# Causal attention: the shift's split moves to GpSimd and its copy to ScalarE

## The chip, the cores and the metric

The kernel runs on one core of a Trainium2 chip. Its five engines run their own instruction streams and meet through semaphores: TensorE (PE, matmuls; PEld is its weight loading), VectorE (DVE), ScalarE (ACT), GpSimd (POOL) and SyncE (SP, which here issues DMA transfers). The metric is device time in microseconds, the median of several runs.

## The reference, cut to what matters

The program normalises `x` (4 sequences of 1024 tokens, 256 channels), runs a causal attention of 16 heads of 16 channels on it, runs a two-layer windowed-attention network on the same normalised input, and joins the two. The change touches the causal attention alone:

```python
xn = _layernorm(x, axis=-1)
Q, K, V = (proj(W_q), proj(W_k), proj(W_v))          # b, 16 heads, 1024, 16
scores = jnp.einsum('bhqd,bhkd->bhqk', Q, K) * DK ** (-0.5)
scores = jnp.where(causal, scores, -jnp.inf)
attn = jax.nn.softmax(scores, axis=-1)
out = jnp.einsum('bhqk,bhkd->bhqd', attn, V)
...
x = x + s * g          # s: causal attention, g: silu of the other branch
```

## The kernel before

A first phase projects Q, K, V, and writes each of Q and K as three bf16 parts. Then `phase_causal` goes through 16 *head groups* (`ITERS`: 4 sequences by 4 groups of 4 heads). For a softmax each query needs the maximum of its scores beforehand, so every head group is handled twice, one group ahead of itself.

*First pass, the maxima.* PE multiplies queries by keys into one of three PSUM banks, the *ring* `ca_pR` (L565); DVE reduces a bank to a maximum per query, stored negated in `ca_mx` (L704 where the causal mask is added, L708 elsewhere). There are 48 such jobs (`NJ`) per group. When all are done, DVE takes the smaller of two halves (`ca_nm`, L714), casts it to bf16 (L716), and subtracts the cast from it for the low part (L718). Both parts lie in `ca_nms`. This is the *split*. PE transposes the parts through a ring bank (L577), DVE copies the 8 by 1024 bf16 values out to `ca_shift` (L723), and SP issues two DMAs (L523) that place them as two extra rows under the queries in `ca_qs`. Since the keys have ones in these rows, the second pass's matmul subtracts the maximum by itself.

*Second pass.* It has 12 steps per group (`STEPS`): in each, PE computes the transposed scores of four heads in two pairs (`ca_pS`, L589), ACT takes the exponential of each pair (`ca_pr`, L675), POOL cuts the blocks on the diagonal (L503, in steps 0 to 3 and 8 to 11), and PE adds the weighted values (`ca_pO`, L610), four heads side by side, one step late. After half a group ACT copies `ca_pO` out (L686), PE turns it (L618), DVE divides (L729, L732) and SP stores it.

The two passes interleave by a written plan: `plan` spreads the next group's maxima over the 12 steps (`PER`), nine *early* jobs of the group after that over steps 9 to 11 (`EARLY`), the shift at step 9 behind four early jobs, and `PLACES` says how many jobs stand before and after each step's two score pairs. Maxima, shift and outputs all take ring banks in that order, job by job. `ring_full` counts what PE has filled, `ring_free` what DVE has emptied. For the last but one group there are no early jobs, and the shift is the only job of step 9. SP's queue holds, per group, the loads of the group two ahead, two stores and the shift.

The second pass of a group cannot start before its shift rows have landed: `pe.wait_ge(shifted[u], ...)`.

Of the kernel before, what the change touches and what calls it, by code (L numbers as in the profile page):

```python
# [8 lines left out]

# [24 lines left out]
GH = 4  # L34
# [338 lines left out]
def phase_causal(nc, K, W, X, QKP, VA, AO, wqkv, qk_scales):  # L373
# [14 lines left out]
    SHIFT_STEP = 9  # L388
    OUT_STEP = 5
# [32 lines left out]

    def span(k):

        half, j = STEPS[k]
        q0 = max(half * HALF, j * P)
        return q0, (half + 1) * HALF - q0

    with ExitStack() as c:
# [26 lines left out]
        ring_full, ring_free = sem("ca_ring_full"), sem("ca_ring_free")  # L456
# [5 lines left out]
        by_dve = [ring_full, ring_free, min_done, hi_done, split_done, rec_done]  # L462
# [10 lines left out]
        @block.gpsimd  # L473
        def _(pool):
            for u in range(SLOTS):
                pool.memset(ks[SHIFT_ROW:SROWS, u, :, :], 1.0).then_inc(ones, 1)
                pool.wait_ge(ones, ONE + u + 1)
            heads = va[:, :, :, :].rearrange("p u t (h w) -> p (u t h) w", w=VW)
            pool.memset(heads[:, :, CD + 1:VW], 0.0).then_inc(va_preset, 1)
            pool.memset(heads[:, :, CD:CD + 1], 1.0).then_inc(va_preset, 1)  # L480

            def spread(u, it):

                pool.wait_ge(loaded[u % SLOTS], ONE + (it + 1 + u // SLOTS) * LOADS * 16)
                pool.sem_inc(K.passed, 1)
                pool.tensor_copy(va[:, u % SLOTS].rearrange("p t (h w) -> p t h w", w=VW)[:, :, :, 0:CD],
                                 vin[:, u % SLOTS].rearrange("p t (h d) -> p t h d", d=CD)).then_inc(va_ready, 1)

            spread(0, 0)

            def step(n, u, it, started, more):
                for i, k in enumerate(DIAGONAL):
                    if i == SPREAD_AT and more:
                        spread(u + 1, it)
                    if i == len(DIAGONAL) // 2 and 0 <= n - SPLIT_AT < 3:
                        split_qkv(pool, W, 0, n - SPLIT_AT)
                    elif i == len(DIAGONAL) // 2 and 0 <= n - TABLE_AT < TPB // 2:
                        scale_tables(pool, K, W, 0, scales, n - TABLE_AT)
                    for pair in range(2):
                        p = pr[:, k % 2, pair, :, 0:P]  # L500
                        pool.wait_ge(p_ready, ONE + 2 + n * 2 * NSTEP + 2 * k + pair + 1)
                        pool.sem_inc(K.passed, 1)
                        pool.affine_select(out=p, in_=p, compare_op=ALU.is_ge, fill=0.0, base=0,  # L503
                                           pattern=[[0, 2], [1, P]], channel_multiplier=-1).then_inc(cut, 1)

            run(pool, lambda: None, step)

        @block.sync
        def _(sp):
# [9 lines left out]
            def place_shift(u, jobs):  # L519

                sp.wait_ge(ring_free, ONE + RING + jobs)
# [4 lines left out]
            def store(n, half, jobs):  # L526
                sp.wait_ge(ring_free, ONE + RING + jobs)
# [3 lines left out]
            def first():  # L531
# [5 lines left out]
                place_shift(0, NJ + 1)  # L537

            def step(n, u, it, started, more):
# [4 lines left out]
                for job, kind, half in sum(at, []):  # L544
                    if kind == "out":
                        store(n - half, half, n * RJ + job + 1)
                    elif kind == "shift":
                        place_shift((u + 1) % SLOTS, n * RJ + job + 1)
            run(sp, first, step)
            store(ITERS - 1, 1, (ITERS - 1) * RJ + NJ + 3)  # L550

        @block.tensor
        def _(pe):
            def ring(job, n):

                pe.wait_ge(ring_free, ONE + n * RJ + job + 1)
# [110 lines left out]
        def _(act):  # L667
            def step(n, u, it, started, more):
                for k in range(NSTEP):
                    q0, w = span(k)  # L670
                    for pair in range(2):
# [4 lines left out]
                                       scale=CS).then_inc(p_ready, 1)  # L676
                    if k == 0 and started:
# [12 lines left out]
            run(act, lambda: None, step)  # L690
# [3 lines left out]
        def _(dve):  # L694
# [16 lines left out]
            def split(n, jobs_before):  # L711

                dve.wait_ge(ring_free, ONE + RING + jobs_before)
                dve.tensor_tensor(nm[:, :, :], mx[:, :, :, 0], mx[:, :, :, 1], ALU.min).then_inc(min_done, 1)  # L714
                dve.wait_ge(min_done, ONE + n + 1)
                dve.tensor_copy(nms[:, :, 0], nm[:, :, :]).then_inc(hi_done, 1)  # L716
                dve.wait_ge(hi_done, ONE + n + 1)
                dve.tensor_tensor(nms[:, :, 1], nm[:, :, :], nms[:, :, 0], ALU.subtract).then_inc(split_done, 1)  # L718

            def take_shift(job):  # L720
                jb, m = job
                dve.wait_ge(ring_full, ONE + m * RJ + jb + 1)
                dve.tensor_copy(shift[:, :], pR[jb % RING][0:2 * GH, :].bitcast(BF16)).then_inc(ring_free, 1)  # L723
# [12 lines left out]
            def first():  # L736
                for idx in range(NJ):
                    take_max(idx, (idx, 0))
                split(0, NJ)
                take_shift((NJ, 0))  # L740
# [3 lines left out]
            def step(n, u, it, started, more):  # L744
                at, _ = plan(started, more)
                for job, kind, which in sum(at, []):
                    if kind == "early":
                        take_max(which, (job, n))
                    elif kind == "max":
                        take_max(which, (job, n))  # L750
                        if which == NJ - 1:
                            split(n + 1, n * RJ + job + 1)
                    elif kind == "shift":

                        dve.wait_ge(shifted[u], ONE + (it + 1) * 2 * 16)
                        take_shift((job, n))
                    else:
                        take_out(n - which, which, (job, n))

            dve.sem_inc(ring_free, RING)  # L760
# [1349 lines left out]
```

## Time and profile before

| | us |
|---|---|
| median of 3 runs | 1919.55 (1918.88 to 1920.72) |
| the profiled execution | 1915.72 |
| its span, first to last instruction | 1913.6 |
| PE busy | 1816.2 (95%) |
| DVE busy | 1462.9 (76%) |
| ACT busy | 1211.3 (63%) |
| POOL busy | 1000.4 (52%) |

The causal phase's second passes run from 133.76 us to about 614 us of the span. Busy time of PE is modelled and includes the drain of a product while the next one streams, so it is an upper bound. An idle time in brackets stands before the instruction that it delayed, with the instruction that ended it.

### The profile page before, as it was taken

The page shows a single profiled execution, that of the slowest core. Times are in us where ns is not written, and L with a number is a line of the kernel's source. Part 1 is how long each engine was busy: PE and PEld are TensorE (multiplying, and loading weights), DVE is VectorE, ACT ScalarE, POOL GpSimd, SP SyncE. Part 2 cuts the span into 40 slices and gives each one's busy share as a digit, 9 for nine tenths or more (in the row PEclk, how much of TensorE's full clock was granted, in tenths as well). Part 3 has the DMA queues.
Part 4 walks back from the last instruction along what each step waited for, and adds up shares of the span by engine and source line. Part 5 has one row for each costly group of instructions (what it writes and reads, how often), then busy time and mean ns, then how long its engine had stood idle before and what let it go on. Part 6 is the DMA issues. An engine that isn't in the chain of part 4 may idle for free. (4 is left out here: it accounts for less than half of the span.)

```text
span 1913.6 us, 37326 instructions
## 1 busy us (share of the span) xinstructions
PE 1816.2 (95%) x12768; PEld 1298.9 (68%) x12768; DVE 1462.9 (76%) x4115; ACT 1211.3 (63%) x2537; POOL 1000.4 (52%) x807
## 2 busy tenths in 40 slices
PE   7979999999998899999997999989999999889998
PEld 6723333333333788888886888868888888778998
DVE  6678888888882899999997544379999999854543
ACT  4606666666666777777776544358777877655553
POOL 5532223223122778777873444367787778444343
PEclk9959999999999999999998999999999999899999
DMA  8983646455430000100022331100000100242222
GB/s 283 306 145 48 79 57 86 65 73 76 60 48 23 15 29 22 29 29 29 22 58 56 104 114 52 34 30 29 29 24 27 29 29 25 65 126 76 79 78 88
DMA packets 142456, 128.10 MB, mean 67 GB/s; under 512 B 31106, under 2 KB 124734, under 8 KB 142014
## 3 DMA queue, kind: packets, MB, share of 16 engines
q1 hardware_dynamic: 141214, 124.68, 28.4%
q8 instruction: 104, 1.70, 0.4%
q10 hardware_dynamic: 1056, 1.05, 0.2%
q14 instruction: 82, 0.67, 0.1%
HBM read 83.46 MB, written 41.96 MB: 66 GB/s over the span
## 5 line engine op out<-in xcount | busy, mean ns | idle before, releaser
L675 ACT ACTIVATE ca_pr<-ca_pS 128x1024 f32<-128x1024 f32 (+3 forms) x384 | 296.5, 811 | 204.9 <-PE ca_pS L589 163.9
L503 POOL TENSOR_SCALAR_AFFINE_SELECT ca_pr<-ca_pr 128x256 f32<-128x256 f32 x256 | 103.2, 406 | 367.5 <-ACT ca_pr L675 363.1
L704 DVE CUSTOM_DVE_ANT_0 ca_masked<-ca_pR,ca_later 128x256 f32<-128x256 f32 (+3 forms) x512 | 235.6, 485 | 44.7 <-PE ca_pR L565 41.6
L565 PE MATMUL ca_pR<-ca_ks,ca_qs 96*128 96x512 bf16 (+3 forms) x768 | 219.5, 344 | 6.8 <-DVEq L760 3.1
L589 PE MATMUL ca_pS<-ca_qs,ca_ks 98*128 98x512 bf16 (+3 forms) x768 | 183.8, 330 | 12.4 <-issue 6.7
L708 DVE TENSOR_REDUCE ca_mx<-ca_pR 128x1 f32<-128x512 f32 x256 | 175.7, 686 | 25.0 <-PE ca_pR L565 23.2
L565 PEld LDWEIGHTS ca_pR<-ca_ks,ca_qs 96*128 96x128 bf16 x768 | 70.5, 97 | 161.7 <-DVE ca_mx L704 90.1
L941 POOL TENSOR_TENSOR wb_tsn<-wb_qk,base 128x512 f32<-128x512 f32 x62 | 136.5, 2223 | 69.0 <-DVE wb_pn L1156 67.6
L941 POOL TENSOR_TENSOR w_tsn<-w_qk,base 128x512 f32<-128x512 f32 x62 | 136.5, 2222 | 69.0 <-DVE w_pn L1156 67.6
L610 PE MATMUL ca_pO<-ca_pr,ca_va 128*32 128x512 f32 (+3 forms) x1536 | 164.5, 500 | 1.6 <-POOL ca_pr L503 0.8
L1012 ACT ACTIVATE w_pe<-w_sm,w_nmax 128x256 f32<-128x256 f32 (+1 forms) x256 | 123.3, 483 | 67.0 <-DVE w_nmax L1146 66.8
L1012 ACT ACTIVATE wb_pe<-wb_sm,wb_nmax 128x256 f32<-128x256 f32 (+1 forms) x256 | 123.2, 483 | 66.3 <-DVE wb_nmax L1146 66.3
L589 PEld LDWEIGHTS ca_pS<-ca_qs,ca_ks 98*128 98x128 bf16 x768 | 62.2, 98 | 114.5 <-ACT ca_pr L675 66.8
L1156 DVE TENSOR_SCALAR wb_pn<-wb_pe,wb_rsum 128x256 f32<-128x256 f32 (+1 forms) x256 | 97.1, 441 | 2.3
L1156 DVE TENSOR_SCALAR w_pn<-w_pe,w_rsum 128x256 f32<-128x256 f32 (+1 forms) x256 | 96.6, 439 | 2.3
L1146 DVE CUSTOM_DVE_ANT_0 w_sm<-w_pS,masks 128x256 f32<-128x256 f32 (+1 forms) x256 | 88.7, 403 | 9.5 <-PE w_pS L1380 9.3
L1146 DVE CUSTOM_DVE_ANT_0 wb_sm<-wb_pS,masks 128x256 f32<-128x256 f32 (+1 forms) x256 | 88.6, 403 | 9.0 <-PE wb_pS L1380 9.0
L949 POOL TENSOR_TENSOR wb_rs<-wb_ssc,mhalf 128x16 f32<-128x16 f32 x32 | 94.0, 2938 | 2.7
L949 POOL TENSOR_TENSOR w_rs<-w_ssc,mhalf 128x16 f32<-128x16 f32 x32 | 93.9, 2934 | 2.7
L1561 POOL TENSOR_TENSOR f_alo<-f_af,f_ahi 128x512 fp32r<-128x512 f32 x40 | 53.3, 1332 | 54.1 <-ACT f_ahi L1624 54.1
L1561 POOL TENSOR_TENSOR fb_alo<-fb_af,fb_ahi 128x512 fp32r<-128x512 f32 x40 | 53.2, 1330 | 52.9 <-ACT fb_ahi L1624 52.9
L1704 DVE SCALAR_TENSOR_TENSOR fb_af<-fb_pH,fb_b1a,fb_gl 128x512 f32<-128x512 f32 x40 | 30.0, 750 | 63.0 <-ACT fb_gl L1621 58.4
(297 smaller groups left out, 5396.3 us busy)
## 6 DMA issues: line engine op xcount, KB each, us to landing
QKP<-p_parts SPq DMA_DIRECT2D x32, 384.0 KB, 3.6
ca_qs<-QKP SPq DMA_DIRECT2D x96, 128.0 KB, 6.5
ca_ks<-QKP SPq DMA_DIRECT2D x96, 128.0 KB, 7.2
w_xt<-X SPq DMA_DIRECT2D x64, 128.0 KB, 2.2
X<-w_x SPq DMA_DIRECT2D x64, 128.0 KB, 1.7
f_hh<-X SPq DMA_DIRECT2D x32, 256.0 KB, 6.0
X<-p_xn SPq DMA_DIRECT2D x8, 512.0 KB, 4.8
VA<-p_vst SPq DMA_DIRECT2D x8, 512.0 KB, 4.7
```

Source lines behind the costliest of these rows:

```text
L565: pe.matmul(bank[:, 0:w], qs[0:SHIFT_ROW, u, h, i * P:(i + 1) * P], ks[0:SHIFT_ROW, u, h, k0:k0 + w], start=True, stop=True).then_inc(ring ...
L589: ins = pe.matmul(pS[:, pair, hh, 0:w], ks[:, u, h, j * P:(j + 1) * P], qs[:, u, h, q0:q0 + w], start=True, stop=True)
L610: ins = pe.matmul(pO[h * VW:(h + 1) * VW, o:o + w], va[:, u, j, h * VW:(h + 1) * VW], pr[:, k % 2, h // 2, h % 2, 0:w], start=j == 0, stop ...
L675: act.activation(pr[:, k % 2, pair, :, 0:w], pS[:, pair, :, 0:w], ACT.Exp, scale=CS).then_inc(p_ready, 1)
L704: dve.tensor_tensor_reduce(masked[:, jb % RING, 0:w], pR[jb % RING][:, 0:w], later[:, 512 - w:512], -1.0, BIG, ALU.add, ALU.min, mx[:, i, ...
L708: dve.tensor_reduce(mx[:, i, h, ch:ch + 1], pR[jb % RING][:, 0:w], AX.X, ALU.max, negate=True).then_inc(ring_free, 1)
L941: pool.tensor_tensor(*sines(w, j, z), ALU.mult).then_inc(S["ts_ready"], 1)
L949: pool.tensor_tensor(rs[:, j % 2], ssc[:, :], K.mhalf[:, :], ALU.pow).then_inc(S["rs_ready"], 1)
L1012: ins = act.activation(pe_[:, h, 0:keys], sm[:, n, 0:keys], ACT.Exp, bias=nmax[:, n:n + 1], scale=-1.0, accum_out=sums[:, h:h + 1])
L1146: ins = dve.tensor_tensor_reduce(sm[:, n, 0:keys], pS[:, n // 2, n % 2, 0:keys], masks[:, j % 2, 0:keys], -1.0, BIG, ALU.add, ALU.min, nma ...
L1156: ins = dve.tensor_scalar(pn[:, h, 0:keys], pe_[:, h, 0:keys], rsum[:, h:h + 1], None, ALU.mult)
L1561: pool.tensor_tensor(alo[:, j, ch], af[:, ch % 2], ahi[:, j, ch].bitcast(F32), ALU.subtract)\
```

## The change

- The cast and the subtraction of the split leave DVE for POOL, which does them behind the two cuts of step 8 (`SPLIT_STEP`), and for the first group at the start. DVE keeps the minimum (`least`), and waits before it until the last split has read `ca_nm`, and before the first early maximum until the minimum has read `ca_mx`.
- The copy of the turned shift leaves DVE for ACT, which does it behind the two exponentials of step 9.
- A ring bank is now freed by DVE (`ring_free`) or, for the shift, by ACT (`ring_copied`). `freed_by` says for each job which of the two counters to wait for and up to what count. The start value of three on `ring_free` is gone; PE simply doesn't wait for its first three banks.

```diff
+    SPLIT_STEP = 8
...
+    def kinds(n):
+
+        if n < 0:
+            return ["max"] * NJ + ["shift"] + ["max"] * NEARLY
+        at, _ = plan(n > 0, min(ITERS - 1 - n, 2))
+        return [{"early": "max"}.get(kind, kind) for _, kind, _ in sum(at, [])]
+
+    KINDS = sum([kinds(n) for n in range(-1, ITERS)], []) + ["out"]
+    FREED = [0] + list(itertools.accumulate(kind != "shift" for kind in KINDS))
+
+    def freed_by(job, n):
+
+        g = n * RJ + job
+        if KINDS[g] != "shift":
+            return ring_free, ONE + FREED[g + 1]
+        return ring_copied, ONE + g + 1 - FREED[g + 1]
...
         def _(pool):
+            def split(n):
+
+                pool.wait_ge(min_done, ONE + n + 1)
+                pool.tensor_copy(nms[:, :, 0], nm[:, :, :]).then_inc(hi_done, 1)
+                pool.wait_ge(hi_done, ONE + n + 1)
+                pool.tensor_tensor(nms[:, :, 1], nm[:, :, :], nms[:, :, 0], ALU.subtract).then_inc(split_done, 1)
...
+                    if k == SPLIT_STEP and more:
+                        split(n + 1)
-            run(pool, lambda: None, step)
+            run(pool, lambda: split(0), step)
...
-            def place_shift(u, jobs):
-                sp.wait_ge(ring_free, ONE + RING + jobs)
+            def place_shift(u, job, n):
+                sp.wait_ge(*freed_by(job, n))
...
             def ring(job, n):
-                pe.wait_ge(ring_free, ONE + n * RJ + job + 1)
+                if n * RJ + job >= RING:
+                    pe.wait_ge(*freed_by(job - RING, n))
                 return pR[job % RING]
...
         def _(act):
+            def take_shift(job):
+                jb, m = job
+                act.wait_ge(ring_full, ONE + m * RJ + jb + 1)
+                act.activation(shift[:, :], pR[jb % RING][0:2 * GH, :].bitcast(BF16), ACT.Copy).then_inc(ring_copied, 1)
...
+                    for job, kind, which in at[k]:
+                        if kind == "shift":
+                            act.wait_ge(shifted[u], ONE + (it + 1) * 2 * 16)
+                            take_shift((job, n))
...
-            def split(n, jobs_before):
-
-                dve.wait_ge(ring_free, ONE + RING + jobs_before)
+            def least(n, job):
+
+                dve.wait_ge(*freed_by(*job))
+                dve.wait_ge(split_done, ONE + n)
                 dve.tensor_tensor(nm[:, :, :], mx[:, :, :, 0], mx[:, :, :, 1], ALU.min).then_inc(min_done, 1)
-                dve.wait_ge(min_done, ONE + n + 1)
-                dve.tensor_copy(nms[:, :, 0], nm[:, :, :]).then_inc(hi_done, 1)
-                dve.wait_ge(hi_done, ONE + n + 1)
-                dve.tensor_tensor(nms[:, :, 1], nm[:, :, :], nms[:, :, 0], ALU.subtract).then_inc(split_done, 1)
-
-            def take_shift(job):
-                jb, m = job
-                dve.wait_ge(ring_full, ONE + m * RJ + jb + 1)
-                dve.tensor_copy(shift[:, :], pR[jb % RING][0:2 * GH, :].bitcast(BF16)).then_inc(ring_free, 1)
...
                     if kind == "early":
+                        if which == 0:
+                            dve.wait_ge(min_done, ONE + n + 2)
                         take_max(which, (job, n))
```

VectorE's instructions around the end of a group's maxima, before. The rows named ISA are the masked maxima and the reading of their accumulators:

```order
L714 TENSOR_TENSOR ca_nm<-ca_mx 128x32
L716 CAST ca_nms<-ca_nm 128x8x4
L718 TENSOR_TENSOR ca_nms<-ca_nm,ca_nms 128x8x4
L708 TENSOR_REDUCE ca_mx<-ca_pR 128x1
L704 ISA ca_masked,ca_mx<-ca_pR,ca_later 128x512
L704 ISA ca_mx 128x1
L708 TENSOR_REDUCE ca_mx<-ca_pR 128x1
L704 ISA ca_masked,ca_mx<-ca_pR,ca_later 128x512
L704 ISA ca_mx 128x1
L723 COPY ca_shift<-ca_pR 8x1024
L708 TENSOR_REDUCE ca_mx<-ca_pR 128x1
```

The same place in the changed program:

```order
L754 TENSOR_TENSOR ca_nm<-ca_mx 128x32
L747 TENSOR_REDUCE ca_mx<-ca_pR 128x1
L743 ISA ca_masked,ca_mx<-ca_pR,ca_later 128x512
L743 ISA ca_mx 128x1
L747 TENSOR_REDUCE ca_mx<-ca_pR 128x1
L743 ISA ca_masked,ca_mx<-ca_pR,ca_later 128x512
L743 ISA ca_mx 128x1
L747 TENSOR_REDUCE ca_mx<-ca_pR 128x1
```

Three of DVE's instructions are gone there: cast, subtraction, and the copy between the fourth and the fifth early maximum.

ScalarE from step 4 of the first group to its end, before (the widths 384, 256 and 128 are steps 9, 10 and 11):

```order
L675 ACTIVATE ca_pr<-ca_pS 128x1024 x8
L675 ACTIVATE ca_pr<-ca_pS 128x2x384 x2
L675 ACTIVATE ca_pr<-ca_pS 128x2x256 x2
L675 ACTIVATE ca_pr<-ca_pS 128x2x128 x2
L675 ACTIVATE ca_pr<-ca_pS 128x1024 x2
```

And in the changed program:

```order
L710 ACTIVATE ca_pr<-ca_pS 128x1024 x8
L710 ACTIVATE ca_pr<-ca_pS 128x2x384 x2
L700 ACTIVATE ca_shift<-ca_pR 8x1024
L710 ACTIVATE ca_pr<-ca_pS 128x2x256 x2
L710 ACTIVATE ca_pr<-ca_pS 128x2x128 x2
L710 ACTIVATE ca_pr<-ca_pS 128x1024 x2
```

The copy of the shift now stands between the exponentials of step 9 and those of step 10.

GpSimd in the changed program, from the start of the causal phase to the end of the second group's cuts of step 8 (before, its list is the same without the rows that write `ca_nms`):

```order
L513 CAST ca_nms<-ca_nm 128x8x4
L515 TENSOR_TENSOR ca_nms<-ca_nm,ca_nms 128x8x4
L529 AFFINE_SELECT ca_pr<-ca_pr 128x2x128 x4
L505 COPY ca_va<-ca_vin 128x32x16
L529 AFFINE_SELECT ca_pr<-ca_pr 128x2x128 x6
L513 CAST ca_nms<-ca_nm 128x8x4
L515 TENSOR_TENSOR ca_nms<-ca_nm,ca_nms 128x8x4
L529 AFFINE_SELECT ca_pr<-ca_pr 128x2x128 x10
L505 COPY ca_va<-ca_vin 128x32x16
L529 AFFINE_SELECT ca_pr<-ca_pr 128x2x128 x6
```

The two new rows stand behind the tenth cut of a group, the second of step 8. TensorE's and SyncE's instructions stand in the same order as before.

## Rows read from the trace of the kernel before

**Rows 1.** Windows: start:end, length, busy PE, PEld, DVE, ACT, POOL; clock, DMA, GB/s

```profile
195.00:225.00 30.00, 29.39 (x209) 10.74 (x207) 26.19 (x87) 19.27 (x27) 6.88 (x18) 1.00 0.55 71
```

**Rows 2.** Waits from 134 to 614 us: total, times, longest

```profile
PEld ca_pR L565 <- DVE ca_mx L704: 79.3, 179, 0.9
...
PEld ca_pS L589 <- DMA ca_qs<-ca_shift: 8.9, 14, 0.8
```

**Rows 3.** Timeline of one turn: start, duration, engine, line, operation [idle before]

```profile
309.56 0.20 DVE L714 TENSOR_TENSOR ca_nm<-ca_mx 128x32 f32<-128x32 f32 x1
...
310.65 0.41 POOL L503 TENSOR_SCALAR_AFFINE_SELECT ca_pr<-ca_pr 128x256 f32<-128x256 f32 x1 [0.50 <-ACT ca_pr L675]
310.80 0.69 DVE L708 TENSOR_REDUCE ca_mx<-ca_pR 128x1 f32<-128x512 f32 x1 [0.39 <-PE ca_pR L565]
...
311.56 0.41 POOL L503 TENSOR_SCALAR_AFFINE_SELECT ca_pr<-ca_pr 128x256 f32<-128x256 f32 x1 [0.49 <-ACT ca_pr L675]
...
312.77 0.61 PE L577 MATMUL ca_pR<-identb,ca_nms 128*8 128x128 bf16 x8
...
313.64 0.67 DVE L723 COPY ca_shift<-ca_pR 8x1024 bf16<-8x1024 bf16 x1
313.74 1.29 ACT L675 ACTIVATE ca_pr<-ca_pS 128x512 f32<-128x512 f32 x2 [1.37 <-PE ca_pS L589]
...
314.35 1.22 SPq L523 DMA_DIRECT2D ca_qs<-ca_shift  x2
...
316.09 0.64 PE L610 MATMUL ca_pO<-ca_pr,ca_va 128*32 128x256 f32 x8
...
316.90 0.60 PE L589 MATMUL ca_pS<-ca_qs,ca_ks 98*128 98x512 bf16 x2 [0.18 <-DMA ca_qs<-ca_shift]
...
317.87 0.56 DVE L704 CUSTOM_DVE_ANT_0 ca_masked<-ca_pR,ca_later 128x384 f32<-128x384 f32 x1 [0.32 <-PE ca_pR L565]
```

**Rows 4.** DVE's groups by shape, 134 to 614 us: busy, mean ns

```profile
L723 DVE COPY ca_shift<-ca_pR 8x1024 bf16<-8x1024 bf16 x15 | 10.1, 674 | 0.8 <-PE ca_pR L577 0.8
...
L716 DVE CAST ca_nms<-ca_nm 128x32 bf16<-128x32 f32 x15 | 5.5, 365 | 0.5
```

**Rows 5.** ACT's groups by shape over the whole span

```profile
L675 ACT ACTIVATE ca_pr<-ca_pS 128x1024 f32<-128x1024 f32 x192 | 186.3, 1022 | 134.3 <-PE ca_pS L589 96.1 <-PE ca_pO L610 38.1
...
L675 ACT ACTIVATE ca_pr<-ca_pS 128x512 f32<-128x512 f32 x64 | 37.1, 597 | 37.9 <-PE ca_pS L589 36.6
...
L259 ACT ACTIVATE p_parts<-p_pQ 128x512 bf16<-128x512 f32 x32 | 19.1, 596 | 16.9 <-PE p_pQ L355 9.2 <-DMA QKP<-p_parts 7.7
```

**Rows 6.** POOL's groups by shape over the whole span

```profile
L209 POOL TENSOR_TENSOR p_parts<-p_rest,p_parts 128x512 bf16<-128x512 f32 x32 | 37.2, 1167 | 28.0 <-ACT p_parts L263 27.2 <-DVE p_mv L295 0.7
...
L486 POOL COPY ca_va<-ca_vin 128x512 f32<-128x512 f32 x16 | 9.7, 609 | 0.0
L947 POOL TENSOR_SCALAR wb_ssc<-wb_ss 128x16 f32<-128x16 f32 x32 | 8.3, 260 | 25.6 <-DVE wb_ss L1129 25.6
```

**Rows 7.** Timeline of the turn towards the last group

```profile
581.58 0.19 DVE L718 TENSOR_TENSOR ca_nms<-ca_nm,ca_nms 128x32 bf16<-128x32 f32 x1
...
581.84 0.61 PE L577 MATMUL ca_pR<-identb,ca_nms 128*8 128x128 bf16 x8
582.02 0.41 POOL L503 TENSOR_SCALAR_AFFINE_SELECT ca_pr<-ca_pr 128x256 f32<-128x256 f32 x1 [0.51 <-ACT ca_pr L675]
...
582.38 0.50 PE L589 MATMUL ca_pS<-ca_qs,ca_ks 98*128 98x384 bf16 x2
...
582.92 0.81 ACT L675 ACTIVATE ca_pr<-ca_pS 128x768 f32<-128x768 f32 x1 [0.16 <-PE ca_pS L589]
...
586.61 1.04 PE L589 MATMUL ca_pS<-ca_qs,ca_ks 98*128 98x512 bf16 x4
```

**Rows 8.** Timeline of the first shift

```profile
122.05 0.68 DVE L723 COPY ca_shift<-ca_pR 8x1024 bf16<-8x1024 bf16 x1 [1.11 <-PE ca_pR L577]
...
125.90 1.37 SPq L523 DMA_DIRECT2D ca_qs<-ca_shift  x2
```

More of the change, by code:

```diff
@@ L10 @@
+import itertools
 import numpy as np
@@ L455, in phase_causal @@
         shifted = [sem(f"ca_shifted{i}") for i in range(SLOTS)]
-        ring_full, ring_free = sem("ca_ring_full"), sem("ca_ring_free")
+        ring_full, ring_free, ring_copied = sem("ca_ring_full"), sem("ca_ring_free"), sem("ca_ring_copied")
         min_done, hi_done, split_done = sem("ca_min_done"), sem("ca_hi_done"), sem("ca_split_done")
@@ L461, in phase_causal @@
         att_stored = K.att_stored
-        by_dve = [ring_full, ring_free, min_done, hi_done, split_done, rec_done]
+        by_dve = [ring_full, ring_free, ring_copied, min_done, hi_done, split_done, rec_done]
         ao_t = AO.rearrange("(b f t p) (g c) -> b f g p t c", b=BATCH, f=2, p=P, g=CG)
@@ L524, in place_shift, with store @@
                                  shift[part * GH:(part + 1) * GH, :]).then_inc(shifted[u], 16)
-            def store(n, half, jobs):
-                sp.wait_ge(ring_free, ONE + RING + jobs)
+            def store(n, half, job, m):
+                sp.wait_ge(*freed_by(job, m))
                 sp.dma_start(ao_t[n // CG, half, n % CG], att[:, half].rearrange("p t h d -> p t (h d)"))\
@@ L536, in first @@
                 load_scales(sp, W, 0, scales, qk_scales)
-                place_shift(0, NJ + 1)
+                place_shift(0, NJ, 0)
             def step(n, u, it, started, more):
@@ L545, in step @@
                     if kind == "out":
-                        store(n - half, half, n * RJ + job + 1)
+                        store(n - half, half, job, n)
                     elif kind == "shift":
-                        place_shift((u + 1) % SLOTS, n * RJ + job + 1)
+                        place_shift((u + 1) % SLOTS, job, n)
             run(sp, first, step)
-            store(ITERS - 1, 1, (ITERS - 1) * RJ + NJ + 3)
+            store(ITERS - 1, 1, NJ + 2, ITERS - 1)
         @block.tensor
@@ L667, in _ @@
         def _(act):
+            def take_shift(job):
+                jb, m = job
+                act.wait_ge(ring_full, ONE + m * RJ + jb + 1)
+                act.activation(shift[:, :], pR[jb % RING][0:2 * GH, :].bitcast(BF16), ACT.Copy).then_inc(ring_copied, 1)
             def step(n, u, it, started, more):
+                at, _ = plan(started, more)
                 for k in range(NSTEP):
@@ L689, in _ @@
             act.sem_inc(p_ready, 2)
-            run(act, lambda: None, step)
+            run(act, lambda: take_shift((NJ, 0)), step)
             copy_out(ITERS - 1, 1)
@@ L738, in first @@
                     take_max(idx, (idx, 0))
-                split(0, NJ)
-                take_shift((NJ, 0))
+                least(0, (NJ - 1, 0))
+                dve.wait_ge(min_done, ONE + 1)
                 for idx in range(NEARLY):
@@ L751, in step @@
                         if which == NJ - 1:
[L752 to L757, printed above, removed]
+                            least(n + 1, (job, n))
+                    elif kind == "out":
                         take_out(n - which, which, (job, n))
-            dve.sem_inc(ring_free, RING)
             run(dve, first, step)
```

## The prediction

> **What bounds the kernel now.** I read the windows of the causal phase first, to see which engine is full. In a stretch of 30 us PE is busy for 29.39, DVE for 26.19, ACT for 19.27 and POOL for 6.88, at full clock [rows 1]. So PE sets the pace, and what DVE loses counts only where PE waits for DVE. Then I read the waits. The weight loads wait 79.3 us for the ring that DVE frees, but that is PEld, which loads ahead of a running product: the time is mostly covered by matmuls. One wait stands out by its regularity: 14 times, 8.9 us in all, the first score weights of a head group wait for the DMA that lays the shift rows into the stack of queries [rows 2]. There are 15 places where one group hands over to the next, so all but one end on that DMA.
>
> The timeline of one such turn shows the chain [rows 3]. PE turns the shift from 312.77 to 313.38. DVE is still in an earlier maximum and copies the shift from 313.64 to 314.31. SP issues two transfers from 314.35. PE finishes its last product of the group (begun at 316.09), is idle for 0.18, and starts the next group's scores at 316.90, which is 2.59 after the end of the copy. The period therefore moves with the end of the shift copy: later, and the next group starts later by the same amount; earlier, and PE gains at most its 0.18 of idle time.
>
> DVE is not late at either end of the turn. Before the first early maximum (310.80) it idles 0.39 for PE, and before the first maximum of the next group (317.87) again 0.32 [rows 3].
>
> **DVE's part.** The change takes from DVE, per group, the cast (365 ns), the subtraction (0.19) and the shift copy (674 ns), 1.23 us in all [rows 4, 7]. I cost this gain at nothing: in both places DVE catches up with PE and waits, so time saved before those points only lengthens the 0.39 and the 0.32. The new waits on DVE (for the minimum before the first early maximum, for the last split before the minimum) come where DVE idles anyway, and both events are old by then.
>
> **POOL's part.** POOL now issues cast and subtraction behind the two cuts of step 8. The second of these runs from 310.65 to 311.06 [rows 3]; the minimum is long done. No row has POOL casting 128x32. From below, a 128x16 operation takes 260 ns; from above, the 128x512 subtraction with bf16 output takes 1167; a one-input copy of 128x512 takes 609 [rows 6]. At 32 elements the small row is the nearer, so I take 0.30 each, 0.1 between them for the semaphore and 0.1 for the event to reach PE (DVE's split, ending at 581.77, reached PE in 0.07 [rows 7]). The split is then visible at 311.06 + 0.30 + 0.10 + 0.30 + 0.10 = 311.86. PE asks for it only at 312.77, because it has scores, a weighted product and early maxima in front. The 0.9 us of cover hides the slower engine. Queued behind on POOL is the first cut of step 9, at 311.56 today, pushed by some 0.3; PE needs the second cut of that step as well, which comes later, so nothing follows. If each POOL operation took more than 0.75 us, the cover would be gone.
>
> **ACT's part.** ACT copies the shift behind the two exponentials of step 9 and is idle then: it waits 1.37 us in front of its next exponential at 313.74 [rows 3]. So it starts when PE has turned the shift. PE's scores ended at 582.88 and ACT answered at 582.92 [rows 7]; with 0.04 to 0.11 of delay the copy starts at about 313.45, 0.19 before DVE does today. Its duration has no row: ACT's copies out of PSUM show no 16-bit input. By the number of elements it is the 1024-element row, 1022 ns; from below it is the 512-element row, 597, if ACT could take 16-bit values two at a time; writing bf16 instead of f32 changes nothing there (596) [rows 5]. DVE does move the 1024 16-bit values in 674 ns, against 0.69 for a maximum over 512 32-bit ones [rows 3, 4], so such pairing exists there. Nothing shows it on ACT and I take 1.02. The copy then ends at 314.47 instead of 314.31: 0.16 later (0.11 to 0.22 with the delay and 0.04 on the duration). The DMA starts 0.16 later, and so does the next group.
>
> On this price the Trainium skill speaks against the change. "ScalarE: Activation LUTs", section "What ACT_TABLE_LOAD costs", gives 186 ns plus 0.833 ns per element for fp32 and bf16 alike with immediate scale and bias, which for 1024 elements makes an estimated 1.04 us. By that the turn loses 0.18 instead of 0.16, and 14 turns 2.5 us instead of 2.2; the trace agrees as far as its f32 row of 1022 ns goes [rows 5].
>
> Behind the copy on ACT are the exponentials of step 10, which move from 313.74 to about 314.4. The cuts and the weighted product of step 10 behind them (316.09) move by about 0.1. That is hidden, because PE waits for the DMA anyway; without that cover it would cost the 0.1.
>
> **The last turn.** Towards the last group there are no early maxima. PE asks for the shift immediately: split ends at 581.77, PE starts at 581.84 [rows 7]. Here POOL has no cover. Its second cut of step 8 ends at 582.43, so PE starts at 582.43 + 0.30 + 0.10 + 0.30 + 0.10 = 583.23, 1.39 later. The shift stands in front of the second half of step 9's scores (582.38), so these start at 583.77 and the second exponential (582.92, 0.81 long) ends at 585.12. ACT copies the shift only then, until 586.14; plus 2.59 makes 588.73 for the next scores, against 586.61: 2.1 us. With 0.26 per operation, the smallest POOL row, it is 2.0, with 0.45 it is 2.4.
>
> **The first shift** is free: DVE copies it at 122.05, but SP, busy with issues of weights, issues the transfer at 125.90 [rows 8]. Two POOL operations and an ACT copy fit into those three microseconds. The ring's two counters change which event PE waits for, not how many waits it has.
>
> **Sum.** 14 turns by 0.16 are 2.2, the last turn is 2.1: 4.3 us on the profiled execution's 1915.72 (span 1913.6, 2.1 outside it), 1920.0. The median of the runs lies 3.8 above the profiled execution, so 1919.55 + 4.3 = 1923.9.
>
> **Rivals.** *ACT takes 16-bit values in pairs.* The copy takes 0.60 and ends at 314.05, 0.26 before DVE's; PE gains its idle 0.18, 14 times, 2.5 us. The last turn then costs 585.12 + 0.60 + 2.59 - 586.61 = 1.7. Result: 0.8 us faster, 1918.7, no measurable change. For it speaks that DVE does this; against it, that no ACT row shows it. The Trainium skill has this rule too: "VectorE: DVE Perf Modes", in the section on the TRN2 errata, lists ScalarE out of PSUM at 172 cycles plus elements over an acceleration factor, which would be an estimated 0.57 us at factor two. No run here shows such a factor.
>
> *DVE is the bound after all*, through the ring: this ends on the other side. Then 1.23 us per group come back 15 times, 18.5 us, less 2.1 at the end: 1903.1. For it speak 26.19 of 30 us on DVE and 79.3 us of weight loads that wait for it. It decides if the 0.39 and 0.32 of DVE's idle time were not real slack, that is if PE's matmuls in front of them were themselves late through the ring. Against it: PE's rows are dense there, and the turn ends on a DMA.
>
> *POOL is slow.* If a cast and a subtraction over runs of four elements cost as much as the 512-element row, 1.17 each, the split is visible at 313.60, 0.83 after PE asks. With ACT's 0.16 that is 0.99 in 14 turns, 13.9; the last turn costs 3.8. Together 17.7: 1937.2. For it speaks that POOL's 16-element operations already take 260 ns, against it that twice the elements hardly take four times as long.
>
> **Chances.** Forecast 0.70, with its own range 1923.1 to 1925.1 (3.5 to 5.5 us: 14 times 0.11 or 0.22, plus 2.0 or 2.4). ACT in pairs 0.08, DVE the bound 0.10, POOL slow 0.12. A change under 0.2%, 3.8 us, can't be told from none by this measurement. The forecast lies just above that, so 0.44 of its 0.70 count as slower and 0.26 as no change. Slower: 0.44 + 0.12 = 0.56. Same: 0.26 + 0.08 = 0.34. Faster: 0.10. The range takes in the first rival and the lower part of the slow POOL: 1916.5 to 1932.
>
> **What would show it.** In the profile after, ACT's copy of the shift takes 1.0 us, not 0.6. The waits still put the first scores down to the DMA 14 times, and the distance between two first scores grows by 0.1 to 0.2. DVE's idle time grows by about what it lost, PE's busy time stays. In the last turn PE waits for POOL over a microsecond in front of the transposes. A shorter period, with DVE busy to the edge, would prove me wrong; so would a PE wait for POOL in every turn.

## The result and the profile after

| | before | after |
|---|---|---|
| median of 20 runs each, us | 1919.31 (1914.76 to 1923.19) | 1924.20 (1919.85 to 1926.98) |
| ratio, 95% interval | | 1.0028 [1.0021, 1.0035] |
| the profiled execution (span) | 1915.72 (1913.6) | 1924.14 (1922.4) |
| distance between the first scores of two groups, regular | 30.10 to 30.17 | 30.26 to 30.31 |
| longer ones among them | 30.28, 30.28 | 30.44, 30.70, 30.43, 30.84 |
| the last turn | 28.49 | 30.17 |

The changed kernel is 4.9 us slower, 0.28% (by the interval 4.0 to 6.7 us). A *turn* in this text is the distance from the first score product of one head group to that of the next. From group 1 to group 15 there are 14 turns: 13 that should be alike, and the last, which is a case of its own. Their sum is 420.43 us before and 425.15 after, 4.7 more. So the turns account for the loss as far as the interval can tell. The two spans differ by more, 8.8 us; the rest goes with the clock (last section). The turn from group 0 to group 1 lies partly at half clock, differs by over 2 us between executions of one kernel, and is not used.

The same 30 us as in [rows 1], at full clock:

```profile
195.00:225.00 30.00, 29.54 (x208) 10.82 (x208) 24.96 (x84) 20.16 (x27) 7.25 (x19) 1.00 0.52 70
```

DVE is lighter by the 1.23 us per group that it was to lose (24.96 against 26.19). PE's busy time hardly moves (29.54 against 29.39). The waits from 134 to 618 us, answering to [rows 2]:

```profile
PEld ca_pR L594 <- DVE ca_mx L743: 79.4, 178, 0.9
...
ACT ca_pr L710 <- PE ca_pO L639: 41.5, 15, 3.3
DVE ca_mx L747 <- PE ca_pR L594: 35.4, 56, 1.1
...
PEld ca_pS L618 <- DMA ca_qs<-ca_shift: 11.7, 15, 1.3
...
PE ca_pS L618 <- DMA ca_qs<-ca_shift: 4.5, 14, 0.8
```

Two rows of before over the same stretch, to compare:

```profile
DVE ca_mx L708 <- PE ca_pR L565: 18.1, 29, 1.9
...
PE ca_pS L589 <- DMA ca_qs<-ca_shift: 1.1, 6, 0.3
```

Two waits moved. The scores' wait for the shift's DMA grew: that of the weight loads from 8.9 to 11.7 us, and PE itself now idles for it 14 times, 4.5 us in all. Before, the view lists 6 such waits of 1.1 us; it leaves out idle times under 0.15 us, and PE's in a regular turn were 0.12 to 0.18. And DVE waits for PE in front of its plain maxima for 35.4 us in 56 waits instead of 18.1 us in 29, 17.3 more, about 14 times the 1.23 that it was freed of. The 79 us of weight loads behind DVE's masked maxima did not move at all, although DVE had less to do.

The timeline of one turn, answering to [rows 3]:

```profile
308.68 0.20 DVE L754 TENSOR_TENSOR ca_nm<-ca_mx 128x32 f32<-128x32 f32 x1
...
309.77 0.41 POOL L529 TENSOR_SCALAR_AFFINE_SELECT ca_pr<-ca_pr 128x256 f32<-128x256 f32 x1 [0.50 <-ACT ca_pr L710]
...
309.99 0.69 DVE L747 TENSOR_REDUCE ca_mx<-ca_pR 128x1 f32<-128x512 f32 x1 [1.11 <-PE ca_pR L594]
310.12 0.21 POOL L513 CAST ca_nms<-ca_nm 128x32 bf16<-128x32 f32 x1
...
310.42 0.25 POOL L515 TENSOR_TENSOR ca_nms<-ca_nm,ca_nms 128x32 bf16<-128x32 f32 x1
...
311.88 0.61 PE L606 MATMUL ca_pR<-identb,ca_nms 128*8 128x128 bf16 x8
...
312.59 1.01 ACT L700 ACTIVATE ca_shift<-ca_pR 8x1024 bf16<-8x1024 bf16 x1 [1.11 <-PE ca_pR L606]
...
313.51 1.42 ACT L710 ACTIVATE ca_pr<-ca_pS 128x512 f32<-128x512 f32 x3
313.63 1.22 SPq L551 DMA_DIRECT2D ca_qs<-ca_shift  x2
...
316.31 0.61 PE L618 MATMUL ca_pS<-ca_qs,ca_ks 98*128 98x512 bf16 x2 [0.40 <-DMA ca_qs<-ca_shift]
```

Read it from the bottom. PE idles 0.40 in front of the first scores and is released by the DMA, which SP issued at 313.63, 0.03 after ACT's copy ended. This is the turn from group 5 to group 6, as in [rows 3], and after the change it is one of the four longer ones (30.44); in the regular turns PE idles 0.22 to 0.26, but for one (from group 4), where a late product leaves no idle time. The copy is 1.01 long. ACT began 0.10 after PE's transposes, DVE began 0.26 after them [rows 3], but DVE needed only 0.67. The split on POOL ends at 310.67, 1.2 us before PE turns it. DVE's idle time before the first early maximum has grown from 0.39 to 1.11: that is the saved work, spent waiting for PE.

The turn towards the last group, answering to [rows 7]:

```profile
583.55 0.41 POOL L529 TENSOR_SCALAR_AFFINE_SELECT ca_pr<-ca_pr 128x256 f32<-128x256 f32 x1 [0.51 <-ACT ca_pr L710]
583.90 0.21 POOL L513 CAST ca_nms<-ca_nm 128x32 bf16<-128x32 f32 x1
584.20 0.25 POOL L515 TENSOR_TENSOR ca_nms<-ca_nm,ca_nms 128x32 bf16<-128x32 f32 x1
...
584.50 0.61 PE L606 MATMUL ca_pR<-identb,ca_nms 128*8 128x128 bf16 x8 [1.06 <-POOL ca_nms L515]
...
585.58 0.81 ACT L710 ACTIVATE ca_pr<-ca_pS 128x768 f32<-128x768 f32 x1 [1.29 <-PE ca_pS L618]
586.28 1.00 ACT L700 ACTIVATE ca_shift<-ca_pR 8x1024 bf16<-8x1024 bf16 x1
...
587.31 1.21 SPq L551 DMA_DIRECT2D ca_qs<-ca_shift  x2
...
589.81 1.04 PE L618 MATMUL ca_pS<-ca_qs,ca_ks 98*128 98x512 bf16 x4 [0.23 <-DMA ca_qs<-ca_shift]
```

Here PE does stand still for POOL, 1.06 us. The scores, the exponential and the copy follow one another behind that wait.

### The profile page after: what moved, and what is told of

Same layout as the page of the kernel before. It is cut to its first block and busy times, and to the rows that moved or that the text cites. A ratio compares the mean times of both kernels' runs of the same rounds, so it can differ in the third digit from the quotient of the medians.

```text
span 1922.4 us, 37356 instructions
## 1 busy us (share of the span) xinstructions
PE 1821.3 (95%) x12768; PEld 1302.9 (68%) x12768; DVE 1445.9 (75%) x4067; ACT 1223.9 (64%) x2553; POOL 1006.7 (52%) x839
## 5 line engine op out<-in xcount | busy, mean ns | idle before, releaser
L1309 PE MATMUL w_pX<-big_hi,w_thi 128*128 128x512 f32 x192 | 78.1, 407 | 0.5 <-DVE w_tlo L1143 0.5
```

## The experiments

All are built from the kernel before or after. Ratios are to the kernel before, run on the same chip; its median there was 1919.04 us beside e1 to e4, 1916.34 beside e5 to e8, 1919.53 beside e9 to e11 and 1918.33 beside e12, so medians of rows from different chips are not compared. "Sum" is what the 14 turns from group 1 to group 15 take more than before's 420.43; 1.9 us of it are 0.1%. Longer turns, which nearly all of these kernels have, are in the sum and not in the column of regular ones.

| kernel | regular turns | last turn | sum | median | ratio |
|---|---|---|---|---|---|
| after | 30.26 to 30.31 | 30.17 | +4.7 | 1924.20 | 1.0028 [1.0021, 1.0035] |
| e1_copy_on_act | 30.26 to 30.34 | 29.03 | +2.4 | 1921.25 | 1.0018 [1.0010, 1.0027] |
| e2_split_on_pool | 30.09 to 30.15 | 29.62 | +1.1 | 1921.69 | 1.0019 [1.0011, 1.0028] |
| e3_dve_loaded | 30.26 to 30.31 | 30.18 | +4.4 | 1926.70 | 1.0040 [1.0025, 1.0055] |
| e4_act_32bit | 29.90 to 29.91 | 29.75 | -0.2 | 1919.00 | 1.0000 [0.9990, 1.0011] |
| e5_after_one_dma | 29.99 to 30.03 | 29.91 | 0.0 | 1918.56 | 1.0007 [0.9998, 1.0016] |
| e6_before_one_dma | 29.90 to 29.95 | 28.49 | -2.9 | 1913.86 | 0.9982 [0.9974, 0.9991] |
| e7_last_on_dve | 30.26 to 30.31 | 28.49 | +3.2 | 1922.77 | 1.0027 [1.0015, 1.0039] |
| e9_one_dma_early_exp | 29.91 to 29.96 | 28.49 | -3.0 | 1913.13 | 0.9965 [0.9952, 0.9979] |
| e10_one_dma_again | 29.91 to 29.95 | 28.49 | -2.9 | 1914.03 | 0.9970 [0.9960, 0.9980] |
| e12_all_three | 29.90 to 29.91 | 29.63 | -1.5 | 1914.28 | 0.9982 [0.9973, 0.9991] |

**e1_copy_on_act**: after, with the split back on DVE (and taken from POOL, not shown).

```diff
...
+                dve.wait_ge(min_done, ONE + n + 1)
+                dve.tensor_copy(nms[:, :, 0], nm[:, :, :]).then_inc(hi_done, 1)
+                dve.wait_ge(hi_done, ONE + n + 1)
+                dve.tensor_tensor(nms[:, :, 1], nm[:, :, :], nms[:, :, 0], ALU.subtract).then_inc(split_done, 1)
```

> The changed kernel with the split back on VectorE: only the copy of the shift is on ScalarE. My theory (a turn ends 2.56 us after the shift copy, so only the copy's end counts): turns of 30.29 us between first scores as in the changed kernel (before 30.12), the last one about 29.05 (before 28.49, changed kernel 30.17); in all 14 x 0.17 + 0.6 = 3.0 us over before, ratio 1.0015. If POOL's split or VectorE's load had a part in the 0.17, the turns would be nearer to 30.12.

The turns came as expected, 30.26 to 30.34 and a last one of 29.03. ACT's copy alone costs what the regular turn lost, 0.16 on average.

**e2_split_on_pool**: after, with the copy back on DVE (and taken from ACT, not shown).

```diff
...
+                dve.tensor_copy(shift[:, :], pR[jb % RING][0:2 * GH, :].bitcast(BF16)).then_inc(ring_copied, 1)
```

> The changed kernel with the copy back on VectorE: only the split is on GpSimd. My theory: turns of 30.12 us as before, since the split has 0.9 us of cover; the last turn 1.1 us longer than before (about 29.6), because there PE waits for GpSimd. In all 1.1 us over before, ratio 1.0006, no measurable change. If a slower split lengthened every turn, they would be 30.2 or more and the whole several us longer.

The regular turns are before's, so the split on POOL is free there; the last costs 1.1 us. The whole time missed: 1.0019 where the turns give 1.0006. The interval begins above that. Part of it goes with the clock (last section), and by the whole times alone e1 and e2 could not be told apart. The turns tell them apart.

**e3_dve_loaded**: after, with two maxima of 0.68 us per group on DVE into a spare tile that nothing reads, one behind the minimum and one where the copy stood.

```diff
...
+                dve.tensor_reduce(spare[:, n, 0:1], later[:, :], AX.X, ALU.max)
...
+                    elif kind == "shift":
+                        dve.tensor_reduce(spare[:, n, 1:2], later[:, :], AX.X, ALU.max)
```

> The changed kernel with useless work put back on VectorE where the split and the copy had been: two maxima over 512 columns per group, 0.69 us each, written to a spare tile; they are not part of the result. My theory: VectorE idles there anyway, turns stay at 30.29 us and the time at that of the changed kernel, ratio to before 1.0025. If VectorE's load counted (VectorE as the bound through the ring), each turn would be up to 1.4 us longer, 31.7, and the whole 20 us.

```profile
L789 DVE TENSOR_REDUCE ca_spare<-ca_later 128x1 f32<-128x512 f32 x15 | 10.2, 681 | 0.0
L756 DVE TENSOR_REDUCE ca_spare<-ca_later 128x1 f32<-128x512 f32 x15 | 10.2, 677 | 0.0
```

These rows (DVE's groups by shape) show 1.36 us per group put back, more than the change had taken, and the regular turn stayed at 30.26 to 30.31. DVE's idle time took the work up: its wait for PE in front of the plain maxima is back at 19.0 us, from 35.4.

```profile
DVE ca_mx L748 <- PE ca_pR L595: 19.0, 27, 1.8
```

The room that DVE gained is not needed. The whole time, 1.0040 from only four runs, came out above the 1.0025 expected; but the interval overlaps after's, and the sum of the turns is not longer.

**e4_act_32bit**: after, with ACT taking the same bits as 512 words of 32 bits.

```diff
-                act.activation(shift[:, :], pR[jb % RING][0:2 * GH, :].bitcast(BF16), ACT.Copy).then_inc(ring_copied, 1)
+                act.activation(shift[:, :].bitcast(F32), pR[jb % RING][0:2 * GH, :], ACT.Copy).then_inc(ring_copied, 1)
```

> The changed kernel with ScalarE copying the same bytes as 512 words of 32 bits in place of 1024 of 16. The copy should take 0.60 us in place of 1.01. My theory: its end comes 0.4 us earlier, the DMA lands before PE is through with its own work, and the turn is then PE's: 29.9 to 30.0 us, 0.2 shorter than before; the last turn about 29.8. In all 14 x -0.2 + 1.3 = -1.5 us against before, ratio 0.9992. Rival: the 0.17 comes from the late exponentials of step 10 or from any handover to ScalarE; then the turn keeps at least a part of it and stays above 30.1.

ACT's group by shape here, and after it the same group of after (busy, mean ns):

```profile
L700 ACT ACTIVATE ca_shift<-ca_pR 8x512 f32<-8x512 f32 x15 | 8.8, 586 | 15.5 <-PE ca_pR L606 15.5
```

```profile
L700 ACT ACTIVATE ca_shift<-ca_pR 8x1024 bf16<-8x1024 bf16 x15 | 15.2, 1011 | 15.5 <-PE ca_pR L606 15.5
```

586 ns instead of 1011, and the regular turn falls by 0.38 us to 29.90. This is the clean test of the main step: the duration of the copy is what the turn pays. The sum of the turns fell less than expected (-0.2 instead of -1.5), because five of them were longer (30.04 to 30.42, last section).

**e5_after_one_dma** and **e6_before_one_dma**: after, and before, with one DMA for both rows of the shift.

```diff
-                for part in range(2):
-                    sp.dma_start(qs[SHIFT_ROW + part:SHIFT_ROW + part + 1, u, :, :],
-                                 shift[part * GH:(part + 1) * GH, :]).then_inc(shifted[u], 16)
+                sp.dma_start(qs[SHIFT_ROW:SROWS, u, :, :], shift[:, :]).then_inc(shifted[u], 16)
...
```

The waits for `shifted` count one transfer instead of two (not shown).

> The changed kernel with both shift rows laid down by one DMA in place of two behind one another; SP's second issue took 0.6 us. My theory (the turn waits for the DMA, and ScalarE's part is only that it starts later): the rows land 0.6 us earlier, PE no longer waits, and the turn is PE's own, about 29.97 us (changed kernel 30.29, before 30.12), though ScalarE's copy and the late exponentials of step 10 are as they were; last turn 29.9. In all 0.7 us under before, ratio 0.9996. Rival: if the late exponentials themselves made the turn longer, it stays at 30.2 or more.

> The kernel before with both shift rows laid down by one DMA; nothing else changed. My theory: turns fall from 30.12 to PE's own 29.90, the last turn stays at 28.49, in all 14 x 0.22 = 3.1 us under before, ratio 0.9984, and no first score waits for the DMA any more. Rival (the turn is not the DMA's): 30.12 stays.

The waits of e6 for this DMA have a single row left:

```profile
PEld ca_pS L587 <- DMA ca_qs<-ca_shift: 5.8, 14, 0.4
```

It is a weight load that stands ready early; the row in which PE itself idles for the DMA is gone. With the DMA off the path, the changed kernel's regular turn is 29.99 to 30.03 and the old one's mostly 29.91: 0.09 remain. Most of that is the price of the exponentials of step 10 that queue behind ACT's copy, which the prediction hid behind the DMA and put at 0.1: the product of step 10 starts 29.41 us after the group's first score in e5 and 29.34 in e6, and with the shorter copy of e4 at 29.33. The whole time of e5 missed: 1.0007 with an interval above the 0.9996 expected, though the sum of its turns is before's. And e6 is faster than both kernels of this case.

**e7_last_on_dve**: after, but for the last group split and copy go back to DVE.

```diff
-                    if k == SPLIT_STEP and more:
+                    if k == SPLIT_STEP and more == 2:
...
+                            if more == 1:
+                                split(n + 1)
...
```

> The changed kernel, but for the last head group VectorE does split and copy as before. 14 turns stay at 30.29, the last returns from 30.17 to 28.49. By the turns alone: 2.4 us over before, ratio 1.0012. Second theory, formed from the half-clock stretches seen in the last group of the changed kernel and of the copy-only and split-only variants (none there in the one profile of before): the stall in the last turn also brings TensorE's clock down there more often, so undoing it returns more than the 1.7 us of the turn, about 3 us against the changed kernel, and the fastest runs of before (under 1917.5) show up again.

The last turn is 28.49 again, so the 1.68 us are all POOL's and ACT's (e1 and e2 have 0.54 and 1.13 of them). The theory that undoing it would give back more through the clock found no support: the time is 1.0027, not lower than the turns say (+3.2 us, 1.0017) but rather higher, and only one of the eight runs was under 1917.5 (1916.77). The next two runs speak against it too: at half clock in the last group the old kernel had nothing in one execution and 6.8 us in the other (e8), the changed one 3.4 us and nothing (e11).

**e8_before_again** and **e11_after_again**: each kernel unchanged, once more, for its trace.

> The kernel before once more, for its profile: the same turns (14 near 30.13, one of 28.49) in every execution, and the spread of its run times (1913.6 to 1923.2) to be found in stretches at half clock, in the last group or later. If the last group of before has them as often as the changed kernel, the second theory on the clock falls.

> The changed kernel once more, for its trace. Regular turns of 30.26 to 30.31 us and a last turn of 30.17 as before. If the four long turns (30.43 to 30.84) come from packets that load instructions and land between the shift's DMA and the next score, they stand at the same turns again, each with such a packet; if they are chance, they stand elsewhere or are gone.

They measured 1920.64 and 1923.08 us. The turns repeat: e8's sum is 420.39 (before 420.43), e11's 425.16 (after 425.15). So the turns belong to the program, not to the execution. What each says of the clock and of the long turns is in the last section.

**e9_one_dma_early_exp** beside **e10_one_dma_again** (e6 once more): with the DMA gone, what does PE wait for at a group's start? In e9 the first exponential no longer waits for the last product of the group before.

```diff
...
-                        act.wait_ge(pv_done, ONE + n * NSTEP + max(k - 1, 0))
+                        act.wait_ge(pv_done, ONE + max(n * NSTEP + k - 1, 0))
```

> Before with two edits: the shift goes out and comes back by one DMA (as in e6_before_one_dma), and the exponential of a group's step 0 no longer waits for the product of step 11 of the group before, but for that of step 10, which was the last reader of its buffer. First theory: with the DMA out of the way TensorE's next wait at a group's start is the first exponential; a regular turn of 29.91 us falls by up to the 0.3 us that the scores wait for it, to about 29.6, in 14 turns some 4 us, and the time to about 0.996 of before; ScalarE's wait for the product (33 us in 14 waits in e6_before_one_dma) shrinks by over half. Rival: the ring of score banks that VectorE's early maxima free is late next at the same place; ScalarE's wait shrinks all the same, but the turn stays at 29.9 us and the time at that of e6_before_one_dma, 0.998.

> The kernel of e6_before_one_dma again, beside e9_one_dma_early_exp on one chip: 0.998 of before, turns of 29.90 to 29.95 us, the last 28.49.

The start of one group in e10:

```profile
315.15 0.60 PE L587 MATMUL ca_pS<-ca_qs,ca_ks 98*128 98x512 bf16 x2
...
317.22 1.94 ACT L673 ACTIVATE ca_pr<-ca_pS 128x1024 f32<-128x1024 f32 x2 [2.36 <-PE ca_pO L608]
...
318.29 0.11 PEld L587 LDWEIGHTS ca_pS<-ca_qs,ca_ks 98*128 98x128 bf16 x2 [0.39 <-ACT ca_pr L673]
...
320.05 0.63 PE L616 MATMUL ca_pR<-ident,ca_ot 128*128 128x128 f32 x4 [0.23 <-DVE ca_mx L702]
```

and in e9:

```profile
314.51 0.60 PE L587 MATMUL ca_pS<-ca_qs,ca_ks 98*128 98x512 bf16 x2
...
315.15 1.94 ACT L673 ACTIVATE ca_pr<-ca_pS 128x1024 f32<-128x1024 f32 x2 [0.98 <-PE ca_pS L587]
...
317.76 0.10 PEld L563 LDWEIGHTS ca_pR<-ca_ks,ca_qs 96*128 96x128 bf16 x1 [0.27 <-DVE ca_mx L706]
...
319.41 0.63 PE L616 MATMUL ca_pR<-ident,ca_ot 128*128 128x128 f32 x4 [0.28 <-DVE ca_mx L702]
```

The exponential starts 0.64 us after the first score instead of 2.07, yet PE reaches the turning of the output 4.90 us after the first score in both (320.05 - 315.15, 319.41 - 314.51). The wait for the exponential has become one for the ring. The rival was right: the turn stays at 29.91. By the whole time alone, 0.9965, the first theory's 0.996 would have looked better than the rival's 0.998; but e10, beside it on the same chip and without the edit, has 0.9970, and the two medians differ by less than their intervals.

**e12_all_three**: after with e4's copy, e5's DMA and e9's wait. If the ring binds at the group's start, does the lighter DVE pay off now?

> The changed kernel with three edits: ScalarE copies the shift as 512 words of 32 bits (e4_act_32bit), one DMA carries it (e5_after_one_dma), and the first exponential of a group waits one product less (e9_one_dma_early_exp). Nothing that hid VectorE at a group's start is then left in front of TensorE but the ring, and VectorE has 1.23 us less to do in every group. Theory: VectorE holds TensorE up only at the group's start, by the time that it takes per bank, and the three instructions that it lost stand elsewhere, where it waits for TensorE anyway; the turn stays at 29.9 us, the last one is about 29.6 (POOL and ScalarE on its path, 1.1 above 28.49), and the time is that of e9_one_dma_early_exp plus one us, 0.997 of before. Rival: with the covers gone VectorE's work per group is the bound; then the 1.23 us come back in part, the turn falls to 29.6 us or less, and the time to 0.995 of before or less.

No. The turn is 29.90 to 29.91, as in e9, and PE turns the output 4.90 us after the first score again. The start of one group in e12:

```profile
342.85 0.60 PE L616 MATMUL ca_pS<-ca_qs,ca_ks 98*128 98x512 bf16 x2
...
344.90 0.55 DVE L741 CUSTOM_DVE_ANT_0 ca_masked<-ca_pR,ca_later 128x384 f32<-128x384 f32 x1
...
345.37 0.69 DVE L745 TENSOR_REDUCE ca_mx<-ca_pR 128x1 f32<-128x512 f32 x1
...
345.97 0.55 DVE L741 CUSTOM_DVE_ANT_0 ca_masked<-ca_pR,ca_later 128x384 f32<-128x384 f32 x1
...
347.75 0.63 PE L645 MATMUL ca_pR<-ident,ca_ot 128*128 128x128 f32 x4 [0.28 <-DVE ca_mx L741]
```

In that stretch DVE takes a masked and a plain bank every 1.07 to 1.08 us in e9, e10 and e12 alike, and none of the three instructions that it lost stands there. The time, 0.9982, came out above the 0.997 expected. The last turn of 29.63 was part of that expectation; two longer turns (30.26 and 30.04) add 0.5 us, and the rest is not settled: the 0.997 was built on e9's 0.9965 from another chip, and the intervals overlap.

## Why the prediction was right, and where it was off

- **The period moves with the end of the shift copy.** Right. Copy end to next score is 2.53 to 2.59 us in the regular turns of before and after alike (the 2.59 is the turn that the prediction read; the others have 2.53 to 2.57). The copy ends 27.73 us after the group's first score instead of 27.57, and the regular turn grew from 30.13 to 30.28 on average, by 0.16 as predicted. e4 moved the same end the other way, and the turn followed until PE had no idle time left.
- **ACT's price.** Right: 1012 ns (predicted 1.02), the f32 row of equal element count [rows 5]. The Trainium skill, "ScalarE: Activation LUTs", section "What ACT_TABLE_LOAD costs", gave an estimated 1.04 us, and the trace agrees within 3%. The rule of the Trainium skill's "VectorE: DVE Perf Modes", in the section on the TRN2 errata, on ScalarE out of PSUM would make an estimated 0.57 us at factor two; with 16-bit operands this run shows no such factor. That rival's consequence was sized fairly: given 32-bit words in e4, the copy took its 0.59 and the turn fell 0.23 below before (it had said 0.18).
- **POOL's part.** Right in its result: no regular turn waits for the split. The two operations were smaller than taken, 209 and 251 ns against 300 each, and PE had the event 0.05 after the second. The cover is 1.2 us instead of 0.9. The first cut of step 9, which was to be pushed by some 0.3, starts at the same place of the turn as before (24.8 us behind the first score).
- **DVE's 1.23 us are worth nothing.** Right, by four runs: after (idle time up), e1 (split back on DVE, the same regular turn), e3 (work put back, no loss), e12 (the other covers removed, no gain). The rival "DVE is the bound after all" saw something real: about 80 us of waits of the weight loads do end on the ring, and in e9 the ring is what PE waits for at a group's start. So at that place DVE sets the pace, not PE. But it is the pace of the maxima themselves, not the split or the copy.
- **Cover for the late exponentials.** Right: the weighted product of step 10 starts 0.06 us later in after at no cost, and e5 shows the price without the cover, up to 0.09.
- **The last turn** is the mis-sized term: 1.68 us against 2.1. The order of the chain was as told. The split was visible 0.54 after the cut's end instead of 0.80 (0.26 of the difference), the copy began while the exponential before it had not ended yet and was a little shorter (0.13 together), and from the copy's end to the next scores it took 2.53 instead of 2.59 (0.06).
- **The sum**: predicted 14 x 0.16 + 2.1 = 4.3; the medians differ by 4.9. The turns that can be compared are 13 regular ones and the last, for which the prediction makes 4.2; they measured 4.7: 13 x 0.16 = 2.1, the last 1.7, and 1.0 from a term that was missing, the longer turns (after has 1.3 us of them over its regular ones, before 0.3). That the total came so close is partly luck: the last turn was put 0.4 too high and the longer turns, at nothing, 1.0 too low, and the two offset each other in part.

## What to carry to other kernels

Find the one event that every period ends on, and price a move by what it does to that event; the change took 1.23 us per group from an engine with slack and put 0.16 us on the chain. When an instruction changes engine, compare its duration on both engines in the operand type that it has: 1024 16-bit values were 0.67 us on DVE and 1.01 on ACT, and viewing them as 512 words closed the gap. Joining the two DMAs of that chain was worth more than any of the moves.

## What the runs showed of the hardware beyond that

**The clock makes one kernel's times differ by several us.** The kernel before was profiled at 1915.72 us; e8, the same program with the same turns, at 1920.64. 88.7 us of the one span and 102.4 us of the other are at the lower clock level (1.2 GHz). One place of difference is the last head group, which has no maxima in it. Windows of before (the last three columns are clock, DMA, GB/s):

```profile
586.00:592.00 6.00, 3.85 (x36) 1.51 (x36) 0.66 (x2) 3.71 (x6) 1.98 (x5) 1.00 0.00 0
592.00:598.00 6.00, 4.97 (x47) 1.54 (x40) 0.02 (x1) 4.22 (x8) 1.98 (x5) 1.00 0.10 22
```

and of e8:

```profile
586.00:592.00 6.00, 3.51 (x32) 1.40 (x29) 0.00 (x0) 3.85 (x7) 2.39 (x6) 0.93 0.00 1
592.00:598.00 6.00, 6.00 (x30) 1.78 (x28) 0.68 (x2) 2.16 (x5) 1.63 (x4) 0.50 0.10 22
```

In both, PE was busy for about 3.5 to 3.9 of 6 us ahead; in e8 the clock then fell to half and PE got through 30 products instead of 47. (The last group starts 1.0 us later in e8; its window from 593 to 599, at a mean clock of 0.58, holds 36.)

The whole record fits this. Behind the last group's first score, the profiles with 41.0 to 44.4 us at half clock (before, e4, e6, e7) need 1326.7 to 1327.8 us to the end, and those with 54.6 to 58.0 (after, e1, e2, e3, e8, e9) 1330.4 to 1332.6. Between before and after it is 5.6 us, which with the 4.7 of the turns, less 1.5 ahead of group 1, makes the 8.8 of their spans. And of the old kernel's 29 runs beside e1 to e4, the eight with a mean granted clock of 0.978 or more (as a share of the full 2.4 GHz) took 1913.6 to 1916.1 us, the six with 0.974 or less 1919.0 to 1921.2. None of e2's eleven runs was above 0.975. Among runs at 0.974 alone, e2's median is 1922.0 and the old kernel's 1920.3, 1.7 us more, nearer to the 1.1 of its turns. Whether e2 had the lower clock by chance or by its program is open. That is why single spans and even medians don't settle differences of one or two us here, and rows of one stretch at full clock do.

**Long turns come at fixed places.** In after the turns from groups 5, 6, 12 and 13 are longer, and in e11 the same four (30.50, 30.78, 30.43, 30.69). In those from 5, 6 and 13 the longer part is between the shift's DMA and the next score, and there a packet of the queue that loads instructions is moved: the DMA view of after, 344.0 to 347.1 us (packets, MB, share),

```profile
q1 hardware_dynamic: 87, 0.15, 18.1%
q14 instruction: 1, 0.01, 0.7%
```

and no such packet between issue and score in any regular turn of after. In e11 the packets come at the same distance from the issue, within 0.03 us (1.0, 1.7 and 1.7 us behind it). The turn from 12 has none; its delay is already there before the shift. So of the four turns that e11's expectation tied to packets, three fit.

The other kernels fit in part. Where the program differs the packets fall elsewhere: before has one 1.0 us behind the issue in its longer turn from 7, and e1, with no packet of q14 between 0 and 2.4 us behind an issue, has no longer turn at all. In the kernels with one DMA the packets are there too (e5: 1.0, 2.0 and 1.7 us behind the issue in the turns from 5, 6 and 13), but these turns are 30.00 to 30.02. Against it stand regular turns with a packet: those from 6 and 13 of e2 have one 1.1 us behind the issue, that from 7 of e3 one 0.8 behind it. And one longer turn is of another kind, the 30.26 from group 4 in e4, e5 and e12: there the product of step 10 is late (29.7 us behind the first score instead of 29.3 to 29.4), and why is open. No run moved a packet alone, so that it causes the delay stays a reading.
